# Sparse attention on one Trainium2 core: exponentials also in PSUM, and the running row's product in PSUM

**Trace summary.** How to read it: one execution, slowest core, us unless ns; L and a number is a source line. 1 busy time by engine, 2 the same in 40 slices (tenths; PEclk the granted TensorE clock), 3 DMA queues, 4 the chain that set the end, 5 groups by cost and what they waited for, 6 DMA issues and landing times.

```text
span 7288.3 us, 89520 instructions
## 1 busy us (share of the span) xinstructions
PE 4167.5 (57%) x17611; PEld 2170.1 (30%) x17775; DVE 5597.9 (77%) x15054; ACT 2911.5 (40%) x4131; POOL 3910.1 (54%) x3913
## 2 busy tenths in 40 slices
PE   1176777753776898789798432332222332218888
PEld 1143444431443555455455200000000000014444
DVE  8688888878777888788788687887778888875622
ACT  0010000012444555455455366666456666505300
POOL 3366556641556466466466777776477777520000
PEclk6577667766888899899899655555555555559899
DMA  3265555533887788688688443334234444363365
GB/s 112 78 201 188 184 182 188 186 123 110 254 265 246 203 253 256 185 253 269 179 268 263 131 127 112 110 112 119 89 101 118 119 120 126 112 250 144 117 225 198
DMA packets 591505, 1252.79 MB, mean 172 GB/s; under 512 B 98642, under 2 KB 318536, under 8 KB 577666
## 3 DMA queue, kind: packets, MB, share of 16 engines
q1 hardware_dynamic: 452498, 929.31, 37.5%
q0 software_dynamic: 138480, 318.26, 17.0%
HBM read 732.89 MB, written 815.78 MB: 212 GB/s over the span
## 4 chain that ended last, share of the span: by engine, by line
PE 33%; DVE 26%; issue 18%; ACT 9%; DMA 6%; POOL 5%; DVEq 3%; SPq 1%; ACTq 0%; POOLq 0%; PEldq 0%
PE PS L1069 11%; ACT X L848 5%; PE PS L1097 4%; PE PS L1081 4%; DMA GS<-srt_src 4%; PE PS L1291 4%; DVE GS L1319 3%; DVE GS L1872 2%; PE PS L1168 2%; DVE X L1319 2%; PE PS L1158 2%; DVE xT L1322 2%; PE PS L1262 2%; POOL R L679 2%; PE PS L1267 2%
## 5 line engine op out<-in xcount | busy, mean ns | idle before, releaser
L679 POOL DMA_INDIRECT GS<-table,idx x2352 | 2286.9, 972 | 980.6 <-issue 699.8
L1097 PE MATMUL PS<-X,xT 128*128 128x288 bf16 (+1 forms) x1484 | 627.6, 524 | 1500.8 <-ACT X L851 1408.6
L1069 PE MATMUL PS<-GS 128*128 128x512 fp8e4 x4992 | 1286.5, 396 | 157.4 <-DVE GS L1722 75.5
L1751 DVE TENSOR_TENSOR_SCAN xT<-GS,xT,PS 128x512 f32<-128x512 bf16 x828 | 1055.3, 1275 | 232.5 <-PE PS L1069 229.2
L874 ACT COPY GS<-PS 128x512 f32<-128x512 f32 x832 | 486.7, 585 | 925.7 <-PE PS L1081 891.5
L679 POOL DMA_INDIRECT R<-vrow,Hx x600 | 634.2, 1057 | 387.3 <-DMA vrow<-GS 212.1
L679 POOL DMA_INDIRECT ad_e<-vrow,Hx x600 | 645.4, 1076 | 339.3 <-issue 176.5
L860 ACT COPY GS<-GS 128x768 bf16 x832 | 691.4, 832 | 214.6 <-issue 111.1
L848 ACT ACTIVATE X<-edges,key_col 128x800 bf16<-128x800 int16 x756 | 706.9, 949 | 3.5
L851 ACT ACTIVATE X<-X,small 128x800 bf16<-128x800 bf16 x756 | 705.3, 946 | 0.0
L1097 PEld LDWEIGHTS PS<-X,xT 128*128 128x128 bf16 x1512 | 100.2, 110 | 2027.3 <-issue 1210.8
(11 more groups left out here) (422 smaller groups left out, 6090.4 us busy)
## 6 DMA issues: line engine op xcount, KB each, us to landing
adj<-aggT SPq DMA_DIRECT2D x209, 1600.0 KB
vrow<-GS SPq DMA_DIRECT2D x832, 256.0 KB
GS<-adj SPq DMA_DIRECT2D x100, 1600.0 KB, 7.6
runs<-GS SPq DMA_DIRECT2D x112, 952.0 KB, 4.0
GS<-srt_keep SPq DMA_DIRECT2D x208, 512.0 KB
GS<-hot_rows SPq DMA_DIRECT2D x156, 512.0 KB
runs<-GS SPq DMA_DIRECT2D x112, 448.0 KB, 2.8
runs_cf<-GS SPq DMA_DIRECT2D x112, 448.0 KB, 4.6
```

Of the source, the lines that this page charges most:

```text
L679: gp.indirect_dma_start(out=dst, out_offset=None, in_=src, in_offset=bass.IndirectOffsetOnAxis(ap=ix, axis=0)).then_inc(s, 16)
L1069: ins = nc.tensor.matmul(PS[:, i % 4, :], h_stage[i % 4][:, (m * SPLIT + q) * D:(m * SPLIT + q + 1) * D], hot[i % 8][:, m * GR:(m + 1) * G ...
L1097: ins = nc.tensor.matmul(PS[:, bank + j, 0:n_col], lo_hot[:, t, :], keys[t][:, 512 * j:512 * j + n_col], start=(t == 0), stop=(t == GE - 1))
L1751: vec.tensor_tensor_scan(V_sb[b], keep_row[i % 8], PS[:, b, :], V_sb[(i - 1) % 4][:, GR - 1:GR] if i else -BIG, ALU.min, ALU.max).then_inc ...
```

**Starting point.**

| quantity | value |
|---|---|
| time, median of 3 runs | 7309.02 us (7302.6 to 7324.55) |
| profiled execution, own time | 7290.11 us |
| its span | 7288.3 us |
| VectorE busy in the span | 5597.9 us (77%) |
| GpSimd busy | 3910.1 us (54%) |
| ScalarE busy | 2911.5 us (40%) |
| TensorE matmul busy | 4167.5 us (57%) |
| attention chunks, first to last product into `tmpr` | 4168.4 to 6379.6 us of the span |
| VectorE, ScalarE, TensorE busy in 4170 to 5180 us (1010 us) | 811.63, 656.00, 303.59 us |

**Reference program.**

```python
def gat_conv(x, ei, W, a_src, a_dst, b, concat):
    h = (x @ W).reshape(n, H, C)                      # H = 4 heads, C = 32
    e = leaky_relu(alpha_s[src] + alpha_d[dst], 0.2)
    m = segment_max(e, dst)
    p = exp(e - m[dst])
    denom = segment_sum(p, dst)
    alpha = p / (denom[dst] + 1e-16)
    out = segment_sum(h[src] * alpha[:, :, None], dst)
    return out + b
```

**Patch.** ScalarE computes the chunk's exponentials a second time, into PSUM bank 0 (`pcp`), right after the first. The scans of the denominators go on reading the copy in SBUF (`pc`) and wait for the first exponential; the row operations read `pcp` and wait for the second. `tmpr`, the product of the running row and its factor, moves from SBUF to PSUM bank 1.

```diff
-        tmpr = sb("tmpr", [P, D])
...
         PS = ctx.enter_context(nc.psum_tensor("PS", [P, 8, 512], fp32))
+        pcp = PS[:, 0, 0:2 * CT * 4].rearrange("p (q t h) -> p q t h", q=2, h=4)
+        tmpr = PS[:, 1, 0:D]
...
                             act.wait_ge(soft_arg, (k - GAT1) * SLOTS * ps["ITER"] + c + 1)
                             nc.scalar.activation(pc[:, :, :, 0:H], dc[:, :, :, 0:H], ACT.Exp).then_inc(soft_exp, 1)
+                            nc.scalar.activation(pcp[:, :, :, 0:H], dc[:, :, :, 0:H], ACT.Exp).then_inc(soft_exp, 1)
...
-                        dve.wait_ge(soft_exp, (k - GAT1) * SLOTS * it + c + 1)
+                        soft = (k - GAT1) * SLOTS * it * 2 + c * 2
+                        dve.wait_ge(soft_exp, soft + 1)
                         for h in range(H):
                             m_den = step(vec.tensor_tensor_scan(sr[:, :, D + h], pc[:, 1, :, h], pc[:, 0, :, h],
                                                                 prev[:, D + h:D + h + 1], ALU.mult, ALU.add))
...
                         after(m_den)
+                        dve.wait_ge(soft_exp, soft + 2)
                         for t in range(ct):
                             if t % 2 == 0:
                                 two = gh[:, t:t + 2]
-                                m = step(tt(two, two, pc[:, 0, t:t + 2, 0:H].unsqueeze(3).to_broadcast([P, 2, H, C]), ALU.mult))
+                                m = step(tt(two, two, pcp[:, 0, t:t + 2, 0:H].unsqueeze(3).to_broadcast([P, 2, H, C]), ALU.mult))
                             p = (sr[:, t - 1, :] if t else prev)[:, 0:D]
                             o = sr[:, t, 0:D]
-                            after(step(tt(hv(tmpr[:, :]), hv(p), pc[:, 1, t, 0:H].unsqueeze(2).to_broadcast([P, H, C]), ALU.mult)))
-                            ins = tt(o, tmpr[:, :], gr[:, t, 0:D], ALU.add)
+                            after(step(tt(hv(tmpr), hv(p), pcp[:, 1, t, 0:H].unsqueeze(2).to_broadcast([P, H, C]), ALU.mult)))
+                            ins = tt(o, tmpr, gr[:, t, 0:D], ALU.add)
```

**Effect.** Run time stayed within half a per cent, down by 0.38%.

The changed kernel takes 7283.96 us (median of 6 runs, 7280.44 to 7287.25) against 7311.13 us before (6 runs, 7302.6 to 7324.55): a ratio of 0.9962, 95% interval 0.9951 to 0.9972, so 27 us less. The forecast was 7317 us, within 7293 to 7343. The profiled execution took 7283.24 us.

What follows compares the result with a forecast made beforehand. The prediction took ScalarE's key activations, through TensorE's item matmul, to set the period in 86 of 112 attention chunks. The second exponential's +17 us and PSUM's -9 us gave +8 us, forecast 7317 us, within 7293 to 7343.

Steps and rivals of the forecast that it cites:

- VectorE's rows mostly do not set the period: Attention passes, 112 chunks: VectorE is busiest but mostly waits on TensorE and ScalarE's keys, idle 0.95 us on average.
- 86 chunks: Attention chunks where VectorE reaches the item addition early and waits for TensorE's last item matmul, 81.7 us in all.
- the second exponential costs 17 us: ScalarE, ahead of the key activations: the added exponential delays the next instruction 0.20 us in 86 chunks, +17 us.
- PSUM saves at best about 10 ns per row operation: VectorE's 35 row operations per chunk: 0.35 us less a chunk, counting in 26 chunks, -9 us.
- the 22 waits marked "issue": VectorE's item addition held by issue 5.9 us in 22 chunks; only there is its row work on the path.
- the sum of +8 us: Whole change in the attention passes: +17 us for the second exponential and -9 us for PSUM operands.
- The way to a faster kernel that the forecast named: VectorE's dependent steps: PSUM shortens each by 40 ns, -36 us in 26 chunks, about 7290 us; chance of faster 0.10.

**Why the prediction was wrong.**

**The main cause of the gain is where the loop's code lies, not the arithmetic.** The change adds one wait instruction per chunk to VectorE's stream. That moves the first instructions of the first attention loop by four places, and the jump back of that loop then waits for its code once instead of twice. In one such jump back, VectorE before waited 2.80 us after the branch, executed one register operation and waited 3.67 us for the next instruction; after, the second wait was 0.03 us. On average of the 11 jumps back the chunk fell from 24.53 to 21.30 us, 35.5 us in all, and the queue that brings the instructions moved 67 packets in the first pass instead of 77. Moving the code alone, by already met waits put once ahead of the loop, made the kernel 0.56% faster (interval 0.39 to 0.72%) with 68 packets; the change made it 0.38% faster (0.28 to 0.49%). With PSUM operands and both exponentials but without the added wait the chunk at the jump back took 24.64 us, the packets were 77 again, and the kernel was 0.27% slower (0.16 to 0.39%) than before.

In the first pass the second wait and the extra packets come and go together in all six kernels (77 or 78 packets with it, 67 or 68 without), which marks it as a wait for code. That the first block fetched ended just behind that register operation is inferred from where the second wait stands and from its going when the code moved; the trace doesn't show which instructions a packet holds. The Trainium skill, "Runtime: NRT & Kernel Launch", section "Instruction fetch mechanics", says that a taken branch whose target is not in the engine's present window waits for a fetch of the target's page. The trace agrees that the wait stands right behind the branch, 2.80 us before the change and 2.99 after. The page speaks of blocks of 16 KiB; the instruction queue moved 145 packets with 1.19 MB in the stretch of the two passes, 8.2 kB each (before the change), and whether two make a block no run here shows.

**That VectorE's rows mostly do not set the period: right.** The forecast said that ScalarE's key activations, queued behind the exponential, set the period in 86 chunks, and that VectorE's own row work counts only at the others. The waits for TensorE there stayed (81.7 us before, 86.2 after), and the ordinary chunks of the first pass, 17.93 us with the added wait alone, took 18.06 us with the whole change, though no row operation grew by more than 3 ns.

**That the second exponential costs 17 us, 0.20 us in each of 86 chunks: right in size.** It moves ScalarE's next instruction by 0.19 us, and the ordinary chunks of the first pass grew by 0.13 us. With the exponential alone the kernel took 0.18% more (0.08 to 0.27%); the medians differ by 14.6 us. In that kernel VectorE also waits longer for its own exponential, so the share of ScalarE's keys in the 14.6 us was not measured by itself.

**That PSUM saves at best about 10 ns per row operation, 9 us in all: right in being small, still too high.** Of the three operations one became 3 ns longer (289 to 292), one 1 ns shorter (292 to 291) and the wide one 5 ns shorter (425 to 420). With both exponentials and one wait in each, operands in PSUM and in SBUF gave 1.0027 (1.0016 to 1.0039) and 1.0018 (1.0008 to 1.0027) of the time before: no gain to be seen. The Trainium skill, "VectorE: DVE Perf Modes", section "The perf-mode tier table (the rule you actually need)", lists fp32 `tensor_tensor` at the same rate from SBUF and with an operand in PSUM; 292 and 291 ns for 128 elements agree.

**The step that failed: the 22 waits marked "issue", 129.4 us, were taken as a fixed cost.** The forecast used them only to tell at which chunks VectorE's rows count, and did not ask what they were. They are the jumps back of the loops, and their length depends on where the code lies. Told apart by pass they would have warned: before the change the same loop, with the same number of instructions (453 to an iteration), took 24.53 us at the jump back in the first pass and 21.24 in the second, so 3.3 us of it could not be the work. They fell to 95.4 us, 34 us that the sum of +8 us had at nothing. Without this term the forecast is not far from what the rest of the change cost on its own, +0.18% to +0.27% (14.6 to 18.2 us between the medians). The way to a faster kernel that the forecast named, dependent steps 40 ns shorter in PSUM, did not happen; that its 7290 us lies near the measured 7284 is chance.

**What to carry to other kernels.**

When the same loop body stalls by different lengths at its jump back in two places, code placement may be in play: read the waits on the engine's queue right behind the branch, and the packets of the instruction queue, before crediting a change inside the loop. A change that adds or removes a single instruction ahead of or inside a hardware loop should be tested against a run that only moves the code. Here that costs eight waits that are already met and gains 38 us (0.56%). The added wait alone gains 0.43% and the whole change 0.38%; these intervals overlap, but in the traces the two passes take 2165.0 us with the code moved, 2164.9 with the added wait alone and 2178.0 with the whole change, which gains in spite of its own work.

**What the runs showed of the hardware.**

- A jump back that waits for code once held VectorE for 2.96 us before and 2.98 us after the change (means of 11 in the second and the first pass), and 3.48 us where it fetched one packet more (second pass after). Where two such waits followed one another they took 6.6 us (2.87 + 3.72, first pass before).
- ScalarE's exponential of 128x112 elements from the same input was 28 to 30 ns shorter into PSUM than into SBUF, and 17 to 19 ns shorter when it came second of the two than when it came first: SBUF first 296 ns, then PSUM 249 (after the change); PSUM first 268 ns, then SBUF 279 (with the second exponential alone, where it was put first).
- GpSimd's gathers took a mean of 954 ns after the change and 952 with PSUM operands and one wait, against 972 before and 973 with the exponential alone: they were shorter when VectorE's row operations read one operand in SBUF instead of two. Why is not shown. Their 44 us of busy time brought no gain here: with PSUM operands and one wait the kernel was no faster than with the exponential alone.
